# Layer 0's last product released by tiles, own queries from masked weights, own rows summed on GpSimd, and five slot fills moved into the attention ring

## The chip, the cores and the metric

One Trainium2 chip, all 8 cores running the same program. Each core holds a whole batch element (1024 rows of 128), cores 0 to 3 the first, 4 to 7 the second, and computes layer 0 and layer 1's keys and values for all 1024 rows. It then produces 256 "own" rows of the output; which 256 it is comes from the input data, not from the program. There is no traffic between cores. The metric is device time of the slowest core in microseconds. Engines: PE (TensorE matmul; PEld its weight loads), DVE (VectorE), ACT (ScalarE), POOL (GpSimd), SP (SyncE, which here issues all DMAs).

## The reference, cut to what matters

```python
xn = layernorm(x)
x  = x + L0_attn(xn) + L0_ffn(xn)      # L0_attn ends in: x2 + gelu(h @ mlp_W1 + b1) @ mlp_W2 + b2
xn = layernorm(x)                       # "the layer 1 norm" below
x  = x + L1_attn(xn) + L1_ffn(xn)

# L1_ffn(x): ordinary attention, then a mixture of 8 experts
q, k, v = heads(x @ Wq), heads(x @ Wk), heads(x @ Wv)     # 16 heads of 8
ctx  = softmax(q @ k.T / sqrt(8)) @ v
out1 = layernorm(x + (ctx @ Wo + bo)) * g1 + b1
...                                     # router, top 2 of 8 experts, second norm

# L1_attn(x): a 3-tap convolution over the rows, then attention (bf16 q, k, v)
xs = conv(x); xs = xs + xs @ pe_w.T
q, k, v = split(xs @ qkv_w.T)
...
```

"a = 0" is L1_ffn's attention (16 heads), "a = 1" L1_attn's (16 heads). Both run through one loop, the ring.

## The kernel before, in words

The order of work on every engine is written out by hand; semaphores (`S[...]`) tie the engines together. The part around the change has three stages.

**End of layer 0.** `TAIL` lists the last units: the MLP products m1 and m2 for two blocks of 512 rows. `last` (L811) computes m2 as 4 tiles of 128 rows, 8 matmul records each, and signals once for the block. DVE adds it to `x_tok` (`unit` kind "m2", L467), takes statistics of the four tiles (L379, L382) and, through ACT's square root, scales them into `stage` (`layer1_norm`, L387).

**Entry to layer 1.** PE's `keys_values(s)` (L969): for block 0 it turns `stage` around (four transposes, L795), multiplies by Wk (L978) and Wv (L998). For block 1 it first picks the core's own 256 rows out of both blocks with 16 matmuls of `stage` against `picked_ident` (L986; the identity times a 0/1 column, so one matmul gives the own rows and the others zero), then turns block 1, multiplies the own rows by Wq (L991) and block 1 by Wk (L994). Products are in float32; keys and queries are then split into three bf16 parts: ACT takes the first (L1444, L1479), DVE the other two (`split_rest`, L594 to L596). `convolve` (L599) is DVE's 3-tap convolution of one block, three instructions. Between them DVE runs, in order: split of keys 0, convolve(0), split of queries, split of keys 1, convolve(1). POOL clears two buffers meanwhile (L1612 `va[1]`, L1616 `qslot[1]`), each held back by `conv_scaled`.

**Slots and ring.** 20 slots (`SLOTS`) hold layer 1's a = 0 keys and queries spread out by selection matmuls: a key slot is 3 matmuls of 512 columns (L1015) and one ACT copy (L1458), a query slot 6 of 256 columns (L1023) and two ACT copies (L1464). The ring has 64 "peaks" per core (`peak_scores`, L1089, two matmuls; DVE's `find_peak` reduces them, L641), one "turn" for each group of 8 peaks (POOL splits the maxima into bf16 parts, L1637 to L1641; PE transposes, L1096; DVE copies to `m_t`, L648; SP sends it with two DMAs into the query slots, L1728), and 64 steps. A step is two `key_scores` (L1111, two matmuls each), two ACT exponentials of 512 columns (L1510) and `sums` (L1125, 8 records). `RING_START` is 8 peaks, turn 0 and 3 more peaks. PE puts `FILLS[i]` slot fills after its i-th item, and waits for all 20 slots and for turn 0's DMAs before the first `key_scores`. The waits and the order here are:

```python
for i, item in enumerate(RING_START):
    ring_work(*item)
    fill_slots(filled, filled + FILLS[i])
    filled += FILLS[i]
pe.wait_ge(S["lv_kept"], 2)
pe.wait_ge(S["slots_kept"], len(SLOTS))
```

`steps` (PE) and `beside` (ACT, DVE) attach other work to numbered steps: the convolved keys, values and queries at steps 2 to 6 (L1042, L1054, L1064), and at step 9 `turn_own`, which transposes the own normalised rows back (L1173) for DVE to add the bias `bo` (L625) into `xb_own`. PE works through its list strictly in order, and each group of a = 1 waits for `slots_loaded`: SP stores the convolved keys and queries to DRAM and reads them back per head (L1708 to L1719) after turn 1 and later.

Of the kernel before, what the change touches and what calls it, by code (L numbers as in the profile page):

```python
# [24 lines left out]
P = 128  # L25
# [35 lines left out]
FIRST_PAIRS = 5  # L61


AHEAD = 11
FILLS = (1, 1, 1, 1, 1, 1, 1, 4, 1, 2, 1, 2)
# [129 lines left out]
def build(nc, t, out):  # L195
    ctx = ExitStack()
    with ctx:
# [6 lines left out]
        def flat(a):  # L204
# [72 lines left out]
        picked_ident = sb("picked_ident", [P, CHUNKS * P])[:, :]  # L277
# [35 lines left out]
            "l_var l_rs l_n l_t_psum l_t_kept own_ready lk_ready lq_ready lv_ready k_hi_kept q_hi_kept k_parts_kept own_psum slots_ready slots_kept picked own_t_psum "  # L313
# [59 lines left out]
        def _(dve):  # L373
# [56 lines left out]
            def unit(kind, n, k=0):  # L430
# [30 lines left out]
                elif kind == "x2":  # L461

                    dve.wait_ge(S["av_kept"], BT * (n + 1))
                    stats(n, xn_of[n], "m_var")
                    link(v.tensor_tensor(x_tok[:, blk(n)], x_tok[:, blk(n)], xn_tok[:, blk(n)], ALU.add))
                    normalise(n, xn_of[n], n1_of[n], "m_rs", n + 1, "m_n")
                elif kind == "m2":  # L467

                    dve.wait_ge(S["m2_ready"], n + 1)
                    v.tensor_tensor(x_tok[:, blk(n)], x_tok[:, blk(n)], ps[:, bank, :], ALU.add).then_inc(S["m2_kept"], 1)  # L470
                    dve.wait_ge(S["m2_kept"], n + 1)
                    stats(n, x_of[n], "l_var")
                    if n == 0:
                        layer1_norm(0)

            def layer1_norm(s):
                if s == 0:
                    dve.wait_ge(S["glu_done"], 2 * FC)
                    normalise(s, x_of[s], lambda j: stage[:, s, tile(j)], "l_rs", s + 1, "l_n")
                else:  # L480
                    first_norm(s, x_of[s], lambda j: stage[:, s, tile(j)], 5, "l_n")
# [135 lines left out]
            split_rest(0, 0, "k_hi_kept", ps[:, 1, :], k_parts, blk(0), "k_parts_kept")  # L617
            convolve(0)
            split_rest(0, 0, "q_hi_kept", ps[:, 0, OWN:2 * OWN], q_parts, slice(0, OWN), "q_parts_kept")
            split_rest(1, 1, "k_hi_kept", ps[:, 1, :], k_parts, blk(1), "k_parts_kept")  # L620
            convolve(1)
            def add_bias():

                dve.wait_ge(S["own_t_psum"], 1)
                v.tensor_tensor(tiled(xb_own), tiled(ps[:, 6, 0:OWN]), rep("bo", OT), ALU.add).then_inc(S["xb_ready"], 1)  # L625
# [98 lines left out]
            def expert_bias():  # L724
# [5 lines left out]
            beside = {9: (add_bias,),  # L730
                      36: (lambda: heads_out(0),), 45: (expert_norm,), 47: (expert_normed,), 49: (keep_out1,),
# [11 lines left out]
            for item in RING_START:  # L743
                ring_work(*item)
# [45 lines left out]
        def _(pe):  # L790
# [21 lines left out]
            def last(bank, src, weights, ready):  # L812

                for j in range(BT):
                    for fc in range(FC):
                        ins = mm(ps[:, bank, tile(j)], src[:, fc * BLK + j * P:fc * BLK + (j + 1) * P],  # L816
                                 weights[:, fc * D:(fc + 1) * D], start=fc == 0, stop=fc == FC - 1)
                ins.then_inc(S[ready], 1)

            def unit(kind, n, k=0):  # L820
# [62 lines left out]
                elif kind == "m2":  # L883
                    pe.wait_ge(S["m1_done"], FC * (n + 1))
                    last(bank, mlp_h[n], w0[:, W0["m2"]:W0["m2"] + HID], "m2_ready")
# [82 lines left out]

            def keys_values(s):  # L969

                pe.wait_ge(landed["w1"], 16)
                pe.wait_ge(S["l_n"], s + 1)
                if s:
                    pe.wait_ge(S["m2_kept"], BLOCKS)
                if s == 0:
                    turn(0, lambda j: stage[:, 0, tile(j)]).then_inc(S["l_t_psum"], 1)
# [3 lines left out]
                else:  # L980

                    pe.wait_ge(S["picked"], CHUNKS)
                    for i in range(OT):
                        for c in range(CHUNKS):
                            n = OT * c + i
                            ins = mm(ps[:, 0, tile(i)], stage[:, n // BT, tile(n % BT)], picked_ident[:, tile(c)],  # L986
                                     start=c == 0, stop=c == CHUNKS - 1)
                    ins.then_inc(S["own_psum"], 1)
                    turn(7, lambda j: stage[:, 1, tile(j)]).then_inc(S["l_t_psum"], 1)
                    pe.wait_ge(S["own_ready"], 1)  # L990
                    mm(ps[:, 0, OWN:2 * OWN], wcol("q"), x3_own, start=True, stop=True).then_inc(S["lq_ready"], 1)  # L991
                    pe.wait_ge(S["l_t_kept"], 2)
                    pe.wait_ge(S["k_parts_kept"], 1)
# [9 lines left out]
            def fill_slots(first, end):  # L1003

                for i in range(first, end):
                    kind, s, u = SLOTS[i]
                    if i >= 2:
                        pe.wait_ge(S["slots_kept"], i - 1)
# [18 lines left out]
            for units in TAIL:  # L1027
                for u in units:
                    unit(*u)
# [6 lines left out]
            def conv_keys(s):  # L1036
# [3 lines left out]
                else:  # L1040
                    pe.wait_ge(S["fold_kept"], 1)
# [16 lines left out]
            def conv_queries():  # L1058

                pe.wait_ge(S["bv_kept"], 2)  # L1060
                pe.wait_ge(S["picked"], 2 * CHUNKS)
# [53 lines left out]
            def sums(g, s):  # L1115
# [4 lines left out]
                if s == 0 and g % GROUPS == 0:  # L1120
                    pe.wait_ge(S["lv_kept" if a == 0 else "bv_kept"], 2)
                    pe.wait_ge(S["values_set"], 2)
# [46 lines left out]
            def turn_own():  # L1169

                pe.wait_ge(S["bq_kept"], 1)
                for j in range(OT):
                    ins = nc.tensor.transpose(ps[:, 6, tile(j)], x3_own[:, tile(j)], ident)  # L1173
                ins.then_inc(S["own_t_psum"], 1)

            steps = ((2, lambda: conv_keys(0)), (3, lambda: conv_keys(1)), (4, lambda: conv_values(0)),
                     (5, lambda: conv_values(1)), (6, conv_queries), (9, turn_own), (36, lambda: gather(0)), (39, lambda: project(0, "o", "wo_ready")),
# [33 lines left out]
            pe.wait_ge(S["slots_kept"], len(SLOTS))  # L1211
# [50 lines left out]
        def _(act):  # L1262
# [212 lines left out]
            act.wait_ge(S["own_psum"], 1)  # L1475
            fn(x3_own, ps[:, 0, 0:OWN], ACT.Copy).then_inc(S["own_ready"], 1)
# [7 lines left out]
            fill_slots(FIRST_SLOTS, len(SLOTS))  # L1484
# [28 lines left out]
            def keep(g):  # L1513
                act.wait_ge(S["av_steps"], KT * (g + 1))
                if g == GROUPS:
# [3 lines left out]
            def route_exp(n, dst, src):  # L1519
# [3 lines left out]
            beside = {2: lambda: conv_keys(0), 3: lambda: conv_keys(1), 4: lambda: conv_values(0),  # L1523
                      5: lambda: conv_values(1), 6: conv_queries,
# [30 lines left out]
        def _(pool):  # L1555
# [11 lines left out]
            for c in range(CHUNKS):  # L1567
                g.tensor_scalar(picked_ident[:, tile(c)], ident, pick(c), None, ALU.mult).then_inc(S["picked"], 1)
# [33 lines left out]
            for c in range(CHUNKS):  # L1602
                g.tensor_scalar(picked_wq[:, tile(c)], w1[:, W1["qkv"]:W1["qkv"] + D], pick(c), None, ALU.mult).then_inc(
                    S["picked"], 1)

# [4 lines left out]
            pool.wait_ge(S["av_ready"], KT)  # L1610
            pool.wait_ge(S["conv_scaled"], 1)
            g.memset(va[1], 1.0).then_inc(S["values_set"], 1)  # L1612

            pool.wait_ge(S["m2_ready"], BLOCKS)
            pool.wait_ge(S["conv_scaled"], 2)
            g.memset(words(qslot[1]), 0.0).then_inc(S["slots_set"], 1)  # L1616


            chunk = lambda j: x_tok[:, j * OWN:(j + 1) * OWN]
            term = r[7][:, 3 * OWN:4 * OWN]  # L1620

            def own_rows():
                link(g.tensor_scalar(x1_own, chunk(0), pick(0), None, ALU.mult))
# [201 lines left out]
```

## Time and profile before

| | |
|---|---|
| time, median of 3 runs | 316.78 us (316.49 to 317.01) |
| the profiled execution | 316.8 us, its slowest core's span 315.0 us |
| spans of the 8 cores | 312.8 to 315.0 us |
| PE busy | 289.0 us, 92% of the span |
| ACT, DVE, POOL busy | 198.4, 193.0, 50.1 us |
| chain that ended last | PE 71%, DVE 13%, ACT 9%, issue 3%, DMA 2% |

The span is the time from the first to the last instruction of the profiled core, core 2; 1.8 us of the execution lie outside it. The chain is followed back from the last instruction, at each step to what released it. PE, the TensorE engine, is the bound in most stages, but not in the stretch from the last m2 product to the ring's first step, where the chain passes from PE to DVE and ACT and back.

### The profile page before, as it was taken

What the parts mean: (1) busy time and instruction counts of PE and PEld (TensorE: products, weight loads), DVE (VectorE), ACT (ScalarE), POOL (GpSimd) and SP (SyncE); (2) the same over time, 40 slices, a digit from 0 to 9 for tenths busy, and PEclk for the clock granted to TensorE, in tenths of its full rate; (3) what the DMA queues carried; (4) which work ended last, traced back from release to release, by engine and by line L of the source; (5) the groups of instructions that cost most, each with busy time, mean ns of one, the idle gap of its engine ahead of it and who ended that gap; (6) DMA issues with size and microseconds to landing.
All of it is one profiled execution on the core that took longest, in us unless ns stands there. A gap on an engine that the chain in (4) does not pass through costs nothing.

```text
span 315.0 us, 4777 instructions; the slowest of 8 cores (312.8 to 315.0 us)
## 1 busy us (share of the span) xinstructions
PE 289.0 (92%) x1754; PEld 163.9 (52%) x1768; DVE 193.0 (61%) x358; ACT 198.4 (63%) x366; POOL 50.1 (16%) x87
## 2 busy tenths in 40 slices
PE   7999989968999997998889799999999898989993
PEld 2555534535554555866534345543434444448993
DVE  4868994996407110445977485688888994514214
ACT  2579866754634727344467766667778889885452
POOL 0092050030005004210422610101101102000000
PEclk9999999999999999999979999999999999999998
DMA  6985010000003000062000081100100000000000
GB/s 138 321 274 128 2 62 37 0 2 0 0 0 102 0 0 1 2 205 63 1 1 0 1 256 49 19 11 4 22 5 2 2 1 3 0 2 0 3 0 17
DMA packets 11367, 13.67 MB, mean 43 GB/s; under 512 B 5192, under 2 KB 8272, under 8 KB 10960
## 3 DMA queue, kind: packets, MB, share of 16 engines
q1 hardware_dynamic: 11344, 13.37, 15.0%
q8 instruction: 14, 0.23, 0.3%
q14 instruction: 9, 0.07, 0.1%
HBM read 12.86 MB, written 0.46 MB: 42 GB/s over the span
## 4 chain that ended last, share of the span: by engine, by line
PE 71%; DVE 13%; ACT 9%; issue 3%; DMA 2%; SPq 0%; ACTq 0%; DVEq 0%
PE ps L809 14%; PE ps L1089 7%; PE ps L1111 6%; PE ps L1125 6%; ACT qk L1510 6%; PE ps L1194 5%; PE ps L816 5%; PE ps L1244 4%; PE ps L802 4%; PE ps L1015 3%; DVE neg_m L641 3%; PE ps L945 2%; PE ps L881 2%; PE ps L923 2%; DMA cst<-in_consts 2%
## 5 line engine op out<-in xcount | busy, mean ns | idle before, releaser
L641 DVE TENSOR_REDUCE neg_m<-ps 128x1 f32<-128x1024 f32 x64 | 75.9, 1221 | 19.6 <-PE ps L1089 19.4
L1510 ACT ACTIVATE qk<-ps 128x512 f32<-128x512 f32 (+1 forms) x128 | 73.1, 600 | 17.5 <-PE ps L1111 17.0
L809 PE MATMUL ps<-we,wf 128*128 128x512 f32 x128 | 57.6, 595 | 1.2 <-ACT we L1304 1.2
L809 PEld LDWEIGHTS ps<-we,wf 128*128 128x128 f32 x128 | 23.3, 190 | 26.6 <-issue 25.8
L1270 ACT ACT_TABLE_LOAD x23 | 29.5, 1283 | 1.1 <-PEq L1818 0.7
L1111 PE MATMUL ps<-qslot,kslot 128*128 128x256 bf16 x128 | 24.4, 275 | 1.3 <-issue 1.3
L1111 PE MATMUL ps<-qk,kslot 128*128 128x256 bf16 x128 | 23.0, 275 | 0.4
L1111 PEld LDWEIGHTS ps<-qslot,kslot 128*128 128x128 bf16 x128 | 10.2, 97 | 20.4 <-ACT qk L1510 8.4
L1125 PE MATMUL ps<-qk,wf 128*32 128x256 f32 x256 | 20.5, 391 | 0.0
L1546 ACT ACTIVATE qk<-ps,cols 128x256 f32<-128x256 f32 x32 | 12.9, 474 | 11.7 <-PE ps L1194 11.7
L1089 PE MATMUL ps<-kslot,qk 128*128 128x512 bf16 x58 | 17.8, 380 | 1.7 <-DVE neg_m L641 1.1
L1089 PE MATMUL ps<-kslot,qslot 128*128 128x512 bf16 x57 | 18.0, 392 | 1.4 <-ACT kslot L1458 0.9
L802 PE MATMUL ps<-big,wf 128*128 128x512 f32 x32 | 15.3, 604 | 2.6 <-issue 2.6
L1194 PE MATMUL ps<-stage_t,we 128*128 128x256 f32 x64 | 16.4, 389 | 0.0
L554 DVE TENSOR_REDUCE nm<-ps 128x1 f32<-128x128 f32 (+7 forms) x8 | 6.1, 759 | 16.6 <-PE ps L925 16.5
L765 DVE SCALAR_TENSOR_TENSOR stage<-ps,gates,stage 128x128 f32<-128x128 f32 x14 | 4.3, 347 | 19.0 <-PE ps L1244 19.0
L1244 PEld LDWEIGHTS ps<-we,qk 128*128 128x128 f32 x128 | 15.3, 192 | 0.3
L1244 PE MATMUL ps<-we,qk 128*128 128x128 f32 x128 | 15.4, 275 | 0.0
L1015 PE MATMUL ps<-big,we 128*128 128x512 bf16 x47 | 13.8, 408 | 1.5 <-DVE big L596 1.0
L1111 PEld LDWEIGHTS ps<-qk,kslot 128*128 128x128 bf16 x128 | 9.7, 98 | 10.6 <-ACT qk L1510 5.1
L1637 POOL CAST m_split<-neg_m 128x8 bf16<-128x8 f32 x8 | 1.5, 191 | 85.3 <-DVE neg_m L641 85.3
L1458 ACT ACTIVATE kslot<-ps,cst 128x512 bf16<-128x512 f32 x16 | 11.0, 688 | 5.4 <-PE ps L1015 5.2
(235 smaller groups left out, 457.8 us busy)
## 6 DMA issues: line engine op xcount, KB each, us to landing
we<-in_L_ffn_We SPq DMA_DIRECT2D x2, 1024.0 KB, 7.2
wf<-in_wf SPq DMA_DIRECT2D x1, 1280.0 KB, 17.6
rot<-in_rot SPq DMA_DIRECT2D x1, 1024.0 KB, 12.8
wf<-in_wf SPq DMA_DIRECT2D x1, 1024.0 KB, 15.5
w<-in_w SPq DMA_DIRECT2D x1, 960.0 KB, 10.1
we<-in_sel_k SPq DMA_DIRECT2D x1, 768.0 KB, 5.3
we<-in_sel_q SPq DMA_DIRECT2D x1, 768.0 KB, 5.1
w<-in_w SPq DMA_DIRECT2D x1, 580.0 KB, 12.3
```

What stands on the lines that cost most here:

```text
L641: v.tensor_reduce(neg_m[:, g % 2, at:at + 1], pair, AX.X, ALU.max, negate=True).then_inc(S["ring_free"], 1)
L802: ins = mm(ps[:, b, :], wf[:, WF[w] + fc * P:WF[w] + (fc + 1) * P], xn_t[:, blk(n)], start=True, stop=True)
L809: ins = mm(ps[:, bank, :], wf[:, at:at + P], src[:, blk(fc)], start=fc == 0, stop=fc == FC - 1)
L816: ins = mm(ps[:, bank, tile(j)], src[:, fc * BLK + j * P:fc * BLK + (j + 1) * P], weights[:, fc * D:(fc + 1) * D], start=fc == 0, stop=fc ...
L1015: ins = mm(ps[:, bank, :], sel_k[:, at:at + P], k_parts[:, part, blk(s)], start=part == 0, stop=part == PARTS - 1)
L1089: ins = mm(ps[:, bank + f, :], qslot[a][:, own_slot(h), tile(qt)], kslot[a][:, h // 2, blk(f)], start=True, stop=True)
L1111: ins = mm(ps[:, score_bank(n), pair * OWN:(pair + 1) * OWN], kslot[a][:, h // 2, tile(s)], qslot[a][:, own_slot(h), :], start=True, stop= ...
L1125: ins = mm(ps[VW * i:VW * (i + 1), 7, 0:OWN], va[a][:, s, GH * (g % GROUPS) + i, :], probs_of(a, step, (i % 2) * 2 * OWN + (i // 2) * OWN, ...
L1194: ins = mm(ps[:, 2 * (e % 2) + half, m * OWN:(m + 1) * OWN], we1[:, at:at + P], o1_t, start=True, stop=True)
L1244: ins = mm(ps[:, bank, tile(j)], qk[:, e % 2, fc * OWN + j * P:fc * OWN + (j + 1) * P], we2[:, at:at + D], start=fc == 0, stop=fc == FC - 1)
L1270: nc.scalar.add_instruction(mybir.InstLoadActFuncSet(name=nc.get_next_instruction_name(), act_func_set_id=TABLES[name], ins=[], outs=[]))
L1510: fn(probs_of(a, step, par * 2 * OWN, 2 * OWN), ps[:, score_bank(n), :], ACT.Exp, scale=HEAD_SCALE[a]).then_inc(S["probs_done"], 1)
```

## The change

What it does, in order of time:

- m2 of block 1 is signalled tile by tile, its tiles alternating between two PSUM banks; DVE adds, takes statistics and aggregates each tile by itself (`last_rows`), and the norm is signalled by tiles.
- The transposes of block 0's norm are issued before m2 of block 1 instead of behind it.
- `picked_ident` and its 16 matmuls go. `own_wq` is Wq times the 0/1 column, one copy for each of 4 chunks; own queries are 4 products of 256 columns that accumulate over all chunks.
- DVE's order becomes: split keys 0, split queries, split keys 1, convolve(0), then peaks, with convolve(1) ahead of turn 0's copy. POOL's clears move behind its first and second `split`.
- `turn_own` and its addition go; POOL sums the own normalised rows and adds `bo`, 8 instructions, behind `split(0)`.
- Five fills (4 key slots, 1 query slot) leave the ring's start and follow steps 0 to 4, through PSUM bank 6. The convolved keys, values and queries move from steps 2 to 6 to steps 5 to 9.
- SP loads the expert weights after turn 1 instead of turn 0; `load_conv(0)` moves behind turn 2.

```diff
-FILLS = (1, 1, 1, 1, 1, 1, 1, 4, 1, 2, 1, 2)
+FILLS = (1, 1, 1, 1, 1, 1, 1, 3, 0, 1, 1, 0)
+UNFILLED = len(SLOTS) - RING_FILLS            # RING_FILLS = 5
...
+            def last_rows(bank):
+
+                for j in range(BT):
+                    row = x_of[1](j)
+                    dve.wait_ge(S["m2_ready"], 2 + j)
+                    v.tensor_tensor(row, row, ps[:, 3 if j % 2 else bank, tile(j)], ALU.add).then_inc(S["m2_kept"], 1)
+                    dve.wait_ge(S["m2_kept"], 2 + j)
+                    link(v.bn_stats(st[:, 1, j, :], row))
+                    ins = v.bn_aggr(mv[:, 1, j, :], st[:, 1, j, :])
+                ins.then_inc(S["l_var"], 1)
...
             split_rest(0, 0, "k_hi_kept", ps[:, 1, :], k_parts, blk(0), "k_parts_kept")
+            split_rest(0, 1, "q_hi_kept", ps[:, 0, OWN:2 * OWN], q_parts, slice(0, OWN), "q_parts_kept")
+            split_rest(1, 0, "k_hi_kept", ps[:, 1, :], k_parts, blk(1), "k_parts_kept")
             convolve(0)
...
             for item in RING_START:
+                if item == ("turn", 0):
+                    convolve(1)
                 ring_work(*item)
...
-            def last(bank, src, weights, ready):
+            def last(bank, src, weights, ready, other=None):
 
                 for j in range(BT):
+                    if other and j >= 2:
+                        pe.wait_ge(S["m2_kept"], j)
...
-                    pe.wait_ge(S["picked"], CHUNKS)
-                    for i in range(OT):
-                        for c in range(CHUNKS):
-                            n = OT * c + i
-                            ins = mm(ps[:, 0, tile(i)], stage[:, n // BT, tile(n % BT)], picked_ident[:, tile(c)],
-                                     start=c == 0, stop=c == CHUNKS - 1)
-                    ins.then_inc(S["own_psum"], 1)
-                    turn(7, lambda j: stage[:, 1, tile(j)]).then_inc(S["l_t_psum"], 1)
-                    pe.wait_ge(S["own_ready"], 1)
-                    mm(ps[:, 0, OWN:2 * OWN], wcol("q"), x3_own, start=True, stop=True).then_inc(S["lq_ready"], 1)
+                    normed_turned(1)
                     pe.wait_ge(S["l_t_kept"], 2)
+                    for c in range(CHUNKS):
+                        ins = mm(ps[:, 0, OWN:2 * OWN], own_wq[:, tile(c)], x3_t[:, c * OWN:(c + 1) * OWN], start=c == 0,
+                                 stop=c == CHUNKS - 1)
...
-            for units in TAIL:
-                for u in units:
-                    unit(*u)
+            for u in [*TAIL[0], *TAIL[1]]:
+                unit(*u)
+            normed_turned(0)
+            for u in TAIL[2]:
+                unit(*u)
...
-            steps = ((2, lambda: conv_keys(0)), (3, lambda: conv_keys(1)), (4, lambda: conv_values(0)),
-                     (5, lambda: conv_values(1)), (6, conv_queries), (9, turn_own), ...
+            steps = (*((n, lambda n=n: fill_slots(UNFILLED + n, UNFILLED + n + 1)) for n in range(RING_FILLS)),
+                     (5, lambda: conv_keys(0)), (6, lambda: conv_keys(1)), (7, lambda: conv_values(0)),
+                     (8, lambda: conv_values(1)), (9, conv_queries), ...
...
-            pe.wait_ge(S["slots_kept"], len(SLOTS))
+            pe.wait_ge(S["slots_kept"], UNFILLED)
...
                 split(n)
                 if n == 0:
-                    own_rows()
+                    clear_values()
+                    pool.wait_ge(S["l_n"], 1 + BT)
+                    link(own_rows(xb_own, flat(stage)))
+                    pool.wait_ge(landed["rows"], 16 * NDMA["rows"])
+                    g.tensor_tensor(tiled(xb_own), tiled(xb_own), rep("bo", OT), ALU.add).then_inc(S["xb_ready"], 1)
+                if n == 1:
+                    clear_queries()
+                    pool.wait_ge(S["m2_kept"], 1 + BT)
+                    own_rows(x1_own, x_tok).then_inc(S["x1_own_ready"], 1)
```

## Rows read from the trace of the kernel before

**Rows 1.** Spans and granted TensorE clock of the cores.
```profile
core 2: 315.0 us, clock 0.992
core 4: 313.2 us, clock 0.995
core 6: 314.9 us, clock 0.992
```
**Rows 2.** Windows, core 2: us, PE, PEld, DVE, ACT, POOL busy (xcount), clock, DMA share, GB/s.
```profile
146.00:150.00 4.00, 2.61 (x16) 1.84 (x15) 3.53 (x15) 2.00 (x4) 0.00 (x0) 1.00 0.01 2
157.00:160.00 3.00, 1.33 (x5) 0.45 (x6) 2.55 (x4) 2.38 (x5) 1.80 (x1) 0.96 0.01 3
160.00:163.00 3.00, 3.00 (x8) 1.03 (x7) 1.79 (x2) 1.81 (x2) 0.00 (x0) 0.50 0.00 0
```
**Rows 3.** Timeline, core 2, layer 0's end to first peak: start, us, what, idle before.
```profile
141.26 1.11 DVE L387 TENSOR_SCALAR stage<-big,mv,rs 128x128 f32<-128x128 f32 x4 [1.56 <-POOL rs L1579]
141.89 3.81 PE L816 MATMUL ps<-w,qk 128*128 128x128 f32 x32 [0.87 <-ACT qk L1318]
...
148.32 1.11 DVE L387 TENSOR_SCALAR stage<-big,mv,rs 128x128 f32<-128x128 f32 x4
...
149.54 2.02 PE L986 MATMUL ps<-picked_ident,stage 128*128 128x128 f32 x16 [0.70 <-issue]
...
151.74 3.51 POOL L1612 MEMSET big<- 128x4096 bf16 x1 [10.60 <-DVE big L603]
...
153.26 0.42 DVE L594 TENSOR_TENSOR stage<-ps,big 128x256 f32<-128x256 f32 x1
153.72 1.68 DVE L595 CAST big<-stage 128x256 bf16<-128x256 f32 x1
...
155.78 0.68 DVE L594 TENSOR_TENSOR stage<-ps,big 128x512 f32<-128x512 f32 x1
...
157.57 0.48 DVE L603 TENSOR_SCALAR big<-big,cols 128x512 f32<-128x512 f32 x1
...
159.47 0.79 PE L1089 MATMUL ps<-kslot,qslot 128*128 128x512 bf16 x2 [0.87 <-ACT kslot L1458]
```
**Rows 4.** Timeline, core 0, the ring's start.
```profile
159.74 9.14 DVE L641 TENSOR_REDUCE neg_m<-ps 128x1 f32<-128x1024 f32 x8 [0.48 <-PE ps L1089]
...
176.41 1.19 ACT L1464 ACTIVATE qslot<-ps 48x512 bf16<-48x512 f32 x2
...
177.71 0.60 PE L1111 MATMUL ps<-qslot,kslot 128*128 128x256 bf16 x4 [1.33 <-issue]
```
**Rows 5.** Chain of waits, core 2: start, us, what.
```profile
163.48 0.43 PE ps L1089 x2
163.91 0.65 PE ps L1015 x3
```
**Rows 6.** Timeline, core 2, the ring's first steps, PE.
```profile
183.78 0.64 PE L1125 MATMUL ps<-qk,wf 128*32 128x256 f32 x8
...
185.32 0.64 PE L1125 MATMUL ps<-qk,wf 128*32 128x256 f32 x8
...
188.25 0.64 PE L1125 MATMUL ps<-qk,wf 128*32 128x256 f32 x8
...
196.58 1.99 PE L1064 MATMUL ps<-big,rot 128*128 128x256 f32 x8
...
203.46 0.44 PE L1173 MATMUL ps<-cst,big 128*128 128x128 f32 x2
```
**Rows 7.** Timeline, core 2, turn 0's DMAs and the first peak of a = 1.
```profile
173.03 1.66 SPq L1728 DMA_DIRECT2D qslot<-m_t  x2
...
214.03 0.59 PE L1089 MATMUL ps<-kslot,qk 128*128 128x512 bf16 x2
```
**Rows 8.** Windows, core 2 (columns as in rows 2).
```profile
175.00:175.50 0.50, 0.50 (x4) 0.24 (x3) 0.21 (x1) 0.46 (x1) 0.40 (x2) 1.00 0.03 6
212.50:213.50 1.00, 0.95 (x13) 0.43 (x11) 0.68 (x2) 0.76 (x2) 0.00 (x0) 1.00 0.10 16
```

More of the change, by code:

```diff
@@ L480, in layer1_norm @@
                 else:
-                    first_norm(s, x_of[s], lambda j: stage[:, s, tile(j)], 5, "l_n")
+                    dve.wait_ge(S["sd_ready"], 5)
+                    link(v.reciprocal(rs[:, s, :], sd[:, s, :]))
+                    for j in range(BT):
+                        v.tensor_scalar(stage[:, s, tile(j)], x_of[s](j), mv[:, s, j, 0:1], rs[:, s, j:j + 1], ALU.subtract,
+                                        ALU.mult).then_inc(S["l_n"], 1)
             ones = one_col[:, 0:1].to_broadcast([P, BLK])
@@ L884, in unit @@
                     pe.wait_ge(S["m1_done"], FC * (n + 1))
-                    last(bank, mlp_h[n], w0[:, W0["m2"]:W0["m2"] + HID], "m2_ready")
+                    if n:
+                        pe.wait_ge(S["p_t_kept"], KT)
+                    last(bank, mlp_h[n], w0[:, W0["m2"]:W0["m2"] + HID], "m2_ready", 3 if n else None)
             pe.wait_ge(S["consts"], 2)
@@ L967, in _, with normed_turned @@
             weigh(KT - 1)
+            def normed_turned(s):
+                for j in range(BT):
+                    pe.wait_ge(S["l_n"], s + 1 + (j if s else 0))
+                    ins = nc.tensor.transpose(ps[:, (0, 7)[s], tile(j)], stage[:, s, tile(j)], ident)
+                ins.then_inc(S["l_t_psum"], 1)
             def keys_values(s):
                 pe.wait_ge(landed["w1"], 16)
-                pe.wait_ge(S["l_n"], s + 1)
-                if s:
-                    pe.wait_ge(S["m2_kept"], BLOCKS)
                 if s == 0:
-                    turn(0, lambda j: stage[:, 0, tile(j)]).then_inc(S["l_t_psum"], 1)
                     pe.wait_ge(S["l_t_kept"], 1)
@@ L1040, in conv_keys @@
                 else:
+                    pe.wait_ge(S["slots_kept"], len(SLOTS))
                     pe.wait_ge(S["fold_kept"], 1)
@@ L1167, in gated_bias @@
                 ins.then_inc(S["bias_psum"], 1)
[L1169 to L1174, printed above, removed]
-            steps = ((2, lambda: conv_keys(0)), (3, lambda: conv_keys(1)), (4, lambda: conv_values(0)),
-                     (5, lambda: conv_values(1)), (6, conv_queries), (9, turn_own), (36, lambda: gather(0)), (39, lambda: project(0, "o", "wo_ready")),
+            steps = (*((n, lambda n=n: fill_slots(UNFILLED + n, UNFILLED + n + 1)) for n in range(RING_FILLS)),
+                     (5, lambda: conv_keys(0)), (6, lambda: conv_keys(1)), (7, lambda: conv_values(0)),
+                     (8, lambda: conv_values(1)), (9, conv_queries), (36, lambda: gather(0)), (39, lambda: project(0, "o", "wo_ready")),
                      (49, turn_out1), (51, route), (58, turn_gates), (60, gated_bias),
@@ L1521, in route_exp @@
                 fn(dst, src, ACT.Exp).then_inc(S["route_exp"], 1)
-            beside = {2: lambda: conv_keys(0), 3: lambda: conv_keys(1), 4: lambda: conv_values(0),
-                      5: lambda: conv_values(1), 6: conv_queries,
+            beside = {**{n: lambda n=n: fill_slots(UNFILLED + n, UNFILLED + n + 1) for n in range(RING_FILLS)},
+                      5: lambda: conv_keys(0), 6: lambda: conv_keys(1), 7: lambda: conv_values(0),
+                      8: lambda: conv_values(1), 9: conv_queries,
                       53: lambda: route_exp(1, tk[:, 2, :], tk[:, 0, :]),
@@ L1604, in _ @@
                     S["picked"], 1)
+            for c in range(CHUNKS):
+                g.tensor_scalar(own_wq[:, tile(c)], wcol("q"), pick(c), None, ALU.mult).then_inc(S["picked"], 1)
             pool.wait_ge(S["h2_ready"], BLOCKS * FC)
```

74 lines of the change are left out of this document (35 added, 39 removed).

## The prediction

> **What bounds the kernel now.** I read the cores' spans first, then the clock by windows, then the timeline of the stretch that the diff touches, and last the chain.
>
> The spans fall into two groups. Cores 2 and 6 need 315.0 and 314.9 us, the slowest of the others 313.2 [rows 1]. The windows say where: on core 2 the granted clock is 1.00, in 160 to 163 us it is 0.50, half speed, 1.2 GHz in place of 2.4. Just before, in 157 to 160, PE was busy 1.33 of 3 us [rows 2]. So about 1.8 us (315.0 - 313.2) of the reported time are PE at half speed while the ring starts, behind a stretch in which it had little to do. The profiled execution's own time is 316.8 against a span of 315.0, so 1.8 lie outside; it stands 0.02 above the median of the runs.
>
> From the last m2 product to the first `key_scores` no one engine is the bound: the chain passes PE, DVE, ACT, DVE, PE and each handover counts in full. At the ring's start DVE and PE are level: 8 reductions back to back take 9.14, 1.14 each [rows 4], and a peak with a key fill 0.43 + 0.65 = 1.08 of PE [rows 5]. From the first step on PE is the bound: steps follow each other at 185.32 - 183.78 = 1.54 [rows 6].
>
> **The change part by part**, first on a core with full clock.
>
> *End of layer 0 and entry to layer 1* (times of core 2) [rows 3]. Block 0's transposes now stand ahead of m2. They need the norm that ends at 141.26 + 1.11 = 142.37; m2 could start at 141.89 before. With about 0.5 for the transposes m2 starts at 142.9, 1.0 later: a cost, and it also leaves PE idle that long. It ends at 141.89 + 3.81 + 1.0 = 146.7. Before, the last block's norm was complete at 148.32 + 1.11 = 149.43, 3.73 behind m2's end. By tiles, three quarters of addition, statistics and aggregation lie under m2 (a tile of m2 is 3.81/4 = 0.95, DVE's three small instructions some 0.7; this, root and reciprocal are my estimates, out of the 3.73 that hold them). Left are the last tile's 0.7, root and reciprocal 0.6, the scaling 1.11: 2.4. Norm at 149.1, a gain of 0.3. The signals by tile hide three of the four transposes.
>
> The own-row product of 2.02 goes, its copy too. The own queries, one product before, become four of 256 columns; the same shape for the convolved queries takes 1.99 [rows 6]. Norm 149.1, transpose and copy 0.9, four products 2.0, copy 0.4: query part at 152.4 against 153.16 by the split's start at 153.26 [rows 3], so 0.75 gained. The split's middle instruction, a cast of 256 columns, took 1.68, as it ran beside POOL's clear, and ended at 155.40 just behind the clear's end, 151.74 + 3.51 = 155.25; on the same engine 256 columns from PSUM took 0.42 at 153.26 under the same clear. With the clear moved away I take 0.35 for the cast, 1.3 gained. The Trainium skill (SBUF — State Buffer, "Who interferes with whom") has VectorE and GpSimd share one port pair under an exclusive lock; by that rule the whole excess goes, and the trace agrees: the cast ends 0.15 behind the clear. The split then no longer holds back keys 1: that split started at 155.78 and can start when Wk's product and ACT's copy are through, at about 153.8. Behind it the chain to the first peak (159.47) is as before. Gain of this part: 1.8. Low end 1.2 (ACT's two query copies of 1.19 in all sit in front of slot 2's copy and eat some), high end 2.2.
>
> *Ring start* (core 0) [rows 4]. Before: first reduction at 159.74, first `key_scores` at 177.71. After, on the same clock less 1.8: first reduction 157.95, eighth ends 167.1. POOL's five small instructions and signals take 1.4 (rows of the convolution, 0.48 for the first [rows 3], now run beside them on DVE, 2.05 in all, and end at 169.15, ahead of which turn 0's copy can't run). PE: turn 0 at 168.5 (0.2), peak 0.43, fill 0.65, peak 0.43, fill of the last query slot 0.75, so 171.0; ACT's two copies of it 1.19: 172.3; first `key_scores` at 172.4. The other gate are turn 0's DMAs: issued at 173.03 [rows 7], their last data moved in 175.0 to 175.5 [rows 8], so 2.5 behind the copy; copy at 169.35, through at 171.9. That is earlier than 172.4, by little. Before it was 177.71, so 5.3 earlier, 3.5 of it from this stage: five fills less on PE and ACT. For the small POOL instructions slowed by the convolution beside them I take off 0.3: 3.2. Ends 2.0 (POOL held through the whole convolution) and 3.6.
>
> *Steps 0 to 4.* What left comes back where PE is the bound. Four key fills of 0.65 [rows 5] and a query fill of 0.75 are 3.35. The nearest row for such an insertion: the step with the convolved keys takes 188.25 - 185.32 = 2.93, less 1.54 and the second peak's 0.43 is 0.96 for a product of 0.86 [rows 6], so 0.1 over the work for both handovers, and ACT's copy costs nothing more. Here ACT has 1.2 of exponentials and 0.69 of copy in a step of 2.2, covered; step 4's query copy, 1.2 + 1.19 against 2.3, just so. I take 3.45. Low end 3.2; high end if ACT's copies (4 x 0.69 + 1.19 = 3.95) all stood on the path: 7.4. `turn_own` goes at 0.44 in the row [rows 6], 0.3 off the path. The moved convolution work costs the same at its new steps. Net cost 3.15.
>
> *Under cover.* POOL's summing of own rows (8 instructions, an estimate of 7 us) starts at about 172 and is wanted at step 7, where ACT now waits for it in front of keeping group 0's sums, with `sums` of group 1 queued behind: step 7 is past 190. `split(1)` waits behind it on POOL, ready near 180, wanted at turn 1 in step 4, near 184. The masked Wq is made 40 us ahead. SP holds turn 1's DMAs ahead of the weights, and the weights are wanted only at the experts. `load_conv(0)` behind turn 2 has the slot of `load_conv(1)` before, whose last data moved in 212.5 to 213.5 [rows 8]; the first peak of a = 1 ran at 214.03 [rows 7]. Cover 0.5; without it what is missing stalls the ring one for one, up to some 1.5.
>
> Sum at full clock: 1.8 + 3.2 - 3.15 = 1.85 gained.
>
> *The clock.* The thin stretch before the fall shrinks: between 153 and 157.7 PE now has slots and peak 0 with gaps of 0.4 and 0.8. Two thinner ones appear: 141.0 to 142.4, and 148.7 to 150.0 with only transposes in it. But 146 to 150 before held 2.61 busy of 4 and the clock stayed at 1.00 [rows 2]. I take it that no core falls. Then the slowest span is 313.2 - 1.85 = 311.35, and with 1.8 outside 313.15. The Trainium skill (TensorE: Matmul & The Clock Gate, Part 1) says that the low clock is the default and activity lifts it; by that alone nothing says that idle time at another place is safer, and a fall that stays would give 315.0.
>
> **Rivals.**
> (a) *The clock still falls on some core.* For: two of eight cores show it now, m2 is made to wait 1.0. Against: the thinnest stretch fills up. 315.0 - 1.85 + 1.8 = 314.95.
> (b) *The start gives less.* Turn 0's copy waits for convolution(1), and POOL's split for its port; or POOL's clear, right behind `split(0)` and 3.51 long, holds turn 0's copy until about 172.2, so the DMAs end at 174.7 and `key_scores` starts 2.3 later than worked out. For: the cast of rows 3. Against: 0.42 at 153.26, an instruction with an input from PSUM, as the copy has, was not held. 315.4 with the clear's whole price, 314.3 with half.
> (c) *ACT's copies don't hide in steps 0 to 4.* Each step becomes a closed loop of PE fill, ACT copy, exponential, `key_scores`. It decides from 1.2 + 0.69 over the step's length on. Price 3.95: the gain of 1.85 turns into a loss of 2.1, 317.1 at full clock and 318.9 with the fall: slower. Against: the convolved keys' step has 0.60 to 0.69 of such a copy and shows 0.1.
> (d) *Nothing moves.* What is pulled ahead is given back at `load_conv(0)` or another wait behind turn 2: stall of 1.5 there and a fall that stays: 316.4.
>
> **How the numbers follow.** Forecast 313.1: 0.52. (a) 0.22. (b) 0.13. (c) 0.07. (d) 0.06. The range: the likeliest case's parts give 312.1 to 314.2, (a) and (b) reach 315.5; I say 312.2 to 315.7, which leaves out (c), (d) and a tail. Within 0.2% (316.15 to 317.4, about what a measurement of this kernel can tell from no change) lie (d) and the full-clock part of (c): 0.08. Slower 0.07. Faster 0.85.
>
> **What would show it.** m2's first record about 1.0 behind ACT's last gelu; last norm tile some 2.4 behind m2's end; no 16-record product; the query cast near 0.35; the first peak 1.8 earlier; eight reductions in 9.1 to 9.2 and the first `key_scores` 14.5 behind the first reduction, released by the query slot's copy; steps 1 to 4 at 2.2, and 2.6 with a second peak; PE from step 11 on as before, 1.85 earlier; clock 1.00 in every window on every core up to the experts. Wrong if the chain in steps 0 to 4 goes by ACT, if turn 0's copy takes microseconds, if PE waits for a DMA at the first peak of a = 1, or if a window with clock 0.50 is anywhere in the slowest core.

## The result and the profile after

| | median (runs) | us outside the slowest span, profiled run |
|---|---|---|
| before | 316.97 (12) | 1.8 |
| after | 315.85 (12) | 1.7 |

The ratio is 0.9967, 95% interval 0.9952 to 0.9982: faster by 1.1 us, where 3.7 were forecast. The time also lies 0.15 above the range. Single runs of after, of four kernels below and of before took 333 to 359 us with cores at a lower clock; the medians contain them, which moves none by more than 0.1, and the ratios leave them out. The kernel once more, on the chip of the first experiments:

> The changed kernel once more, on the chip of the next three, so that each can be set beside it. All theories: some 0.3% below the kernel before, 315.9 us where that has 317.0; a window at clock 0.5 to 0.7 in 170 to 174 us on about half the cores; on odd cores the first peak of a = 1 released by the DMA kslot<-kb_dram.

It took 315.91 beside 316.93 for before, ratio 0.9973 (0.9959 to 0.9988).

The first thing to read is again the list of cores, now of after: span and granted clock.

```profile
core 0: 313.4 us, clock 0.995
core 1: 313.0 us, clock 1.000
core 2: 312.0 us, clock 1.000
core 3: 314.4 us, clock 0.995
core 4: 313.0 us, clock 0.991
core 5: 312.3 us, clock 0.996
core 6: 313.5 us, clock 0.990
core 7: 312.8 us, clock 1.000
```

Before, two cores stood 1.7 above the rest [rows 1]. Now the cores lie between 312.0 and 314.4, and no group stands apart. The windows of cores 3, 0 and 5, in this order (us, PE, PEld, DVE, ACT, POOL busy, clock, DMA share, GB/s), show the reason:

```profile
166.00:170.00 4.00, 2.35 (x10) 0.62 (x8) 3.67 (x5) 2.98 (x5) 1.93 (x4) 1.00 0.00 0
170.00:174.00 4.00, 3.62 (x14) 1.80 (x15) 2.30 (x3) 0.69 (x1) 3.88 (x4) 0.65 0.01 2
...
166.00:170.00 4.00, 1.97 (x10) 0.53 (x9) 3.11 (x5) 2.43 (x4) 2.37 (x6) 1.00 0.00 0
170.00:174.00 4.00, 4.00 (x15) 1.93 (x15) 2.55 (x3) 0.69 (x1) 4.00 (x2) 0.57 0.01 2
...
166.00:170.00 4.00, 1.97 (x10) 0.55 (x9) 3.10 (x5) 2.42 (x4) 2.38 (x6) 1.00 0.00 0
170.00:174.00 4.00, 3.10 (x20) 1.71 (x20) 3.60 (x4) 1.87 (x3) 4.00 (x2) 1.00 0.01 2
```

In what follows, a fall is a stretch in which a core's granted clock is at half speed. The clock of 160 to 163 is 1.00 on every core: the fall of [rows 2] is gone. It is at 0.57 to 0.65 in 170 to 174 instead, on cores 0, 3, 4 and 6. The pair of cores 0 and 5 is worth a second look: in the window ahead PE was busy 1.97 us with 10 records on both, and one fell to half speed and the other didn't. (The mean of 0.996 of core 5 has another source: its clock is 0.64 in 309 to 312, where PE is busy 0.00.) From the first peak to the first `key_scores` the four cores without a fall took 16.28 us, all to within 0.01; those with one took 17.44 to 17.97.

The timeline of core 3 of after, from the end of layer 0 to turn 0 (start, us, what, idle before and its releaser; of this and the later timelines only some rows are shown):

```profile
141.56 1.11 DVE L389 TENSOR_SCALAR stage<-big,mv,rs 128x128 f32<-128x128 f32 x4 [1.55 <-POOL rs L1594]
142.74 0.66 PE L993 MATMUL ps<-cst,stage 128*128 128x128 f32 x4 [1.40 <-DVE stage L389]
143.23 3.74 PE L833 MATMUL ps<-w,qk 128*128 128x128 f32 x32
148.41 1.12 DVE L499 TENSOR_SCALAR stage<-big,mv,rs 128x128 f32<-128x128 f32 x4
150.69 1.97 PE L1009 MATMUL ps<-big,own_wq 128*128 128x256 f32 x8 [0.78 <-ACT big L1456]
153.57 0.29 DVE L614 CAST big<-stage 128x256 bf16<-128x256 f32 x1
157.93 0.59 PE L1111 MATMUL ps<-kslot,qslot 128*128 128x512 bf16 x2 [0.87 <-ACT kslot L1474]
...
167.69 0.48 DVE L622 TENSOR_SCALAR big<-big,cols 128x512 f32<-128x512 f32 x1
167.84 0.37 POOL L1656 CAST m_split<-neg_m 128x8 bf16<-128x8 f32 x1 [26.38 <-DVE neg_m L655]
168.20 0.75 DVE L624 SCALAR_TENSOR_TENSOR big<-big,cols 128x512 f32<-128x512 f32 x1
168.29 0.72 POOL L1657 TENSOR_TENSOR m_rest<-neg_m,m_split 128x8 f32<-128x8 f32 x1
168.99 0.75 DVE L626 SCALAR_TENSOR_TENSOR big<-big,cols 128x512 f32<-128x512 f32 x1
169.08 0.71 POOL L1658 CAST m_split<-m_rest 128x8 bf16<-128x8 f32 x1
169.87 0.20 POOL L1659 TENSOR_TENSOR m_rest<-m_rest,m_split 128x8 f32<-128x8 f32 x1
170.13 0.19 POOL L1660 CAST m_split<-m_rest 128x8 bf16<-128x8 f32 x1
170.38 0.23 PE L1118 MATMUL ps<-ident_b,m_split 128*24 128x128 bf16 x1 [1.86 <-POOL m_split L1660]
170.38 3.51 POOL L1631 MEMSET big<- 128x4096 bf16 x1
170.64 0.21 DVE L662 COPY m_t<-ps 24x128 bf16<-24x128 bf16 x1 [0.90 <-PE ps L1118]
...
207.95 0.42 SPq L1744 DMA_DIRECT2D qk<-qb_dram  x1
...
211.35 0.45 SPq L1746 DMA_DIRECT2D kslot<-kb_dram  x1
...
213.41 0.60 PE L1111 MATMUL ps<-kslot,qk 128*128 128x512 bf16 x2 [0.44 <-DMA kslot<-kb_dram]
```

*Entry to layer 1.* m2 starts 1.67 behind the start of block 0's scaling (143.23 - 141.56), against 0.63 before [rows 3]: the 1.04 of waiting that was forecast. From m2 to the first peak it is 14.70, before 17.58 (159.47 - 141.89). Net 1.83 gained.

*Turn 0.* Five tiny POOL instructions make turn 0's operand. Two took 0.20 and 0.19; the three beside the convolution took 0.37, 0.72 and 0.71. Add start and length: they end at 168.21, 169.01 and 169.79, and the DVE instruction beside each ends at 168.17, 168.95 and 169.74. Each POOL instruction ends 0.04 to 0.06 behind the DVE instruction, whether that took 0.48 or 0.75, so I read it as held until that one ends, not as slowed. The split takes 2.54 (167.84 to 170.38), and PE stands idle for 1.86 at its end, ahead of turn 0. This idle stretch is the one ahead of the clock's fall.

*a = 1.* At 213.41 PE waits 0.44 for a slot of keys from DRAM. Only the odd cores wait there (0.37 to 0.44). This peak needs the eight DMAs of `load_conv(0)`, and on an odd core SP issues them some 0.49 apart, the first here at 207.95, the eighth at 211.35.

### The profile page after: what moved, and what is told of

Same layout as the page of the kernel before. It is cut to its first block, busy times and chain, and to the rows that moved or that the text cites. A ratio compares the mean times of both kernels' runs of the same rounds, so it can differ in the third digit from the quotient of the medians.

```text
span 314.4 us, 4775 instructions; the slowest of 8 cores (312.0 to 314.4 us)
## 1 busy us (share of the span) xinstructions
PE 287.7 (92%) x1756; PEld 162.9 (52%) x1756; DVE 192.7 (61%) x360; ACT 196.7 (63%) x365; POOL 57.2 (18%) x95
## 4 chain that ended last, share of the span: by engine, by line
PE 67%; DVE 15%; ACT 8%; issue 3%; DMA 3%; SPq 2%; POOL 1%; DVEq 0%; ACTq 0%; POOLq 0%
PE ps L824 14%; PE ps L1111 6%; DVE neg_m L655 6%; PE ps L1133 6%; ACT qk L1524 5%; PE ps L1146 5%; PE ps L1210 5%; PE ps L833 5%; PE ps L1260 4%; PE ps L817 4%; PE ps L965 2%; PE ps L943 2%; DMA cst<-in_consts 2%; PE ps L869 2%; PE ps L1034 2%
## 5 line engine op out<-in xcount | busy, mean ns | idle before, releaser
L1111 PE MATMUL ps<-kslot,qk 128*128 128x512 bf16 x64 | 19.1, 380 | 1.6 <-DVE neg_m L655 1.1
L1111 PE MATMUL ps<-kslot,qslot 128*128 128x512 bf16 x64 | 19.6, 391 | 1.1 <-ACT kslot L1474 0.9
```

The costliest lines, as they stand in the source:

```text
L1111: ins = mm(ps[:, bank + f, :], qslot[a][:, own_slot(h), tile(qt)], kslot[a][:, h // 2, blk(f)], start=True, stop=True)
```

## The experiments

Every number "from the rows" is a difference of two starts in the timeline of the profiled run. On cores without a fall such numbers agree within 0.05, except the last stretch of the odd cores, which spreads more (138.55 to 138.83 in e3_warm). e0_after, e1_conv_later, e2_load0 and e3_warm ran on one chip, the others on a second, each beside before. The columns are the stretches into which the sum of the prediction falls; the last two are for even and odd cores.

| kernel | median | m2 to first peak | first peak to first `key_scores` | from there to the end |
|---|---|---|---|---|
| before | 316.97 | 17.58 | 18.60; 20.30 with fall | 135.2, 135.2 |
| after | 315.85 | 14.71 | 16.28; to 17.97 with fall | 138.0, 138.65 |
| e1_conv_later | 314.17 | 14.70 | 15.06 | 138.7, 139.25 |
| e2_load0 | 315.82 | 14.71 | 16.28; to 17.8 with fall | 138.0, 138.2 |
| e3_warm | 314.73 | 14.71 | 16.28 | 138.05, 138.6 |
| e4_fills_back | 315.93 | 14.71 | 19.69 | 135.7, 136.2 |
| e5_fill_ahead | 314.35 | 14.71 | 15.82 | 138.1, 138.7 |
| e6_three | 313.64 | 14.71 | 14.77 | 138.75, 138.95 |
| e7_turns_behind | 315.56 | 15.58 | 16.27; to 17.9 with fall | 138.0, 138.6 |
| e8_before_warm | 315.43 | 17.50 | 18.61 | 135.2, 135.2 |
| e9_pieces | 312.65 | 14.71 | 14.72 | 138.1, 138.3 |
| e10_pieces_turns | 312.42 | 15.58 | 14.73 | 138.1, 138.25 |

**The clock in after.** Eight products that nobody reads, in the idle time ahead of turn 0's wait.

```diff
             def turn_maxima(g):
+                if g == 0:
+                    for _ in range(8):
+                        mm(ps[:, 6, :], ident_b[:, :], kslot[0][:, 0, 0:BLK], start=True, stop=True)
                 pe.wait_ge(S["m_split_ready"], g + 1)
```

> Eight matmuls of 512 columns into an unused bank (some 1.7 us) stand on PE ahead of its wait for split(0), where it is idle 1.86 us; they compute nothing that is used. Theory A (the clock falls because PE has little to do ahead of turn 0): the windows at 170 to 174 us show clock 1.00 on every core, key_scores starts about 3.8 us behind turn 0 everywhere (5.3 now on cores whose clock fell), and the slowest core loses its 1.4 us: 314.5 us. Rival B: the clock falls all the same, or the time stays at 315.9.

314.73, ratio 0.9939 (0.9918 to 0.9959), 1.18 below after on the same chip. The windows of core 3 (columns as above):

```profile
166.00:170.00 4.00, 3.70 (x17) 1.41 (x17) 3.03 (x5) 2.31 (x4) 2.49 (x6) 1.00 0.00 0
170.00:174.00 4.00, 3.10 (x20) 1.72 (x19) 3.66 (x4) 1.93 (x4) 4.00 (x2) 1.00 0.01 2
```

Nothing was taken away and work was added, and all eight spans lie in 311.8 to 312.3. The idle time ahead of turn 0 is the cause of the fall, and the fall costs 1.2 of the median.

**The clock in before.** The same medicine for the fall of [rows 2].

```diff
+                    if i == 2:
+                        busy(4)
                     bank = slot_bank(i)
...
             def peak_scores(n):
+                if n == 0:
+                    busy(4)
```

> The kernel before with eight matmuls of 512 columns into an unused bank, four ahead of the third slot fill and four ahead of the first peak, where PE waits; they compute nothing that is used. Theory A (the fall at 160 us in the kernel before comes from the thin stretch in front of it and costs 1.8 us in the slowest core): no window at 0.5, 315.2 us, so that the change is worth 0.5 us where neither kernel's clock falls. Rival: 317.0 as before.

315.43, ratio 0.9959 (0.9945 to 0.9973): before's fall costs 1.45 of 316.88, the median of before beside it on the same chip. The windows of core 2, which had 0.50 in [rows 2]:

```profile
157.00:160.00 3.00, 2.89 (x14) 1.12 (x13) 2.52 (x5) 2.38 (x5) 1.80 (x1) 1.00 0.01 3
160.00:163.00 3.00, 3.00 (x15) 1.37 (x14) 3.00 (x3) 2.60 (x4) 0.00 (x0) 1.00 0.00 0
```

The two kernels can now be compared at full clock: 315.43 against 314.73. These medians come from two chips, and the intervals of the two ratios overlap, so the times alone don't fix the difference; the rows of the odd cores, summed up under point 3 of the next section, give the same 0.7. So the change is worth 0.7, where the sum said 1.85; and it trades a fall of 1.45 for one of 1.18, where the forecast had one of 1.8 go and none come.

**The fills alone.** The five slot fills back at the start, all else as in after.

```diff
-RING_FILLS = 5
+RING_FILLS = 0
-FILLS = (1, 1, 1, 1, 1, 1, 1, 3, 0, 1, 1, 0)
+FILLS = (1, 1, 1, 1, 1, 1, 1, 4, 1, 2, 1, 2)
```

> The changed kernel with all 20 slot fills in the ring's start again, in the places of the kernel before; the rest of the change stays, convolve(1) ahead of turn 0's copy too. Theory A (the fills left PE without work ahead of turn 0): 4 fills stand ahead of turn 0, PE's idle time there shrinks to under 0.7 us, no core's clock falls at 170 us, key_scores starts 17 to 18 us behind the first reduction (16.1 in the changed kernel with full clock) and the first steps give 3.4 us back: at full clock 1 us better than the changed kernel's 312.5 or as good, and the slowest core without the fall: 314.3 to 315.0 us. Rival B (moving the fills is a gain by itself, as 3.2 less 3.15 plus covers): slower than the changed kernel, 316.5.

315.93, ratio 0.9984 (0.9967 to 1.0001): no clear gain over before, and above the expected 314.3 to 315.0. From the rows the start grows by 3.41 (16.28 to 19.69) and what follows shrinks by 2.35, so the move of the fills is worth 1.06 at full clock. Start and steps are nearly a trade, and the difference between two large terms decides. No window of this kernel's start shows a fall; PE's idle time ahead of turn 0 is 0.98. Without the fills' move the rest of the change stands at 315.93 against 315.43 of e8_before_warm: what layer 0's end gives (1.83), the ring's start takes back through the held POOL instructions (19.69 against 18.60) and through the steps (0.5 on even cores, 1.0 on odd).

**The held POOL instructions.** The convolution of block 1 moved from ahead of turn 0's copy to step 2.

```diff
-            beside = {36: (lambda: heads_out(0),), ...
+            beside = {2: (lambda: convolve(1),), 36: (lambda: heads_out(0),), ...
...
-                if item == ("turn", 0):
-                    convolve(1)
                 ring_work(*item)
```

> convolve(1) moves from in front of turn 0's copy to DVE's step 2. Theory A (port and clock): POOL's five instructions of split(0), 2.5 us beside the convolution, go back to the 1.3 us of the kernel before; turn 0 on PE follows 1.2 us earlier, PE's idle time ahead of it shrinks from 1.86 to about 0.7 us, and the clock no longer falls at 170 us on most cores (it falls on 4 of 8 now). Gain of 1.2 us on a core with full clock, 2.5 us in the slowest core: 313.5 us. Rival B (the clock falls for another reason, or the first key_scores has another gate): split 1.3 us but the time within 0.5 us of the changed kernel's 315.9. Rival C (fills in the steps eat what the start gives): same, 315.5 to 315.9.

314.17, ratio 0.9923 (0.9903 to 0.9944), 0.7 above the expected 313.5. Core 1, the timeline:

```profile
168.01 0.19 POOL L1654 CAST m_split<-neg_m 128x8 bf16<-128x8 f32 x1 [26.38 <-DVE neg_m L655]
168.28 0.21 POOL L1655 TENSOR_TENSOR m_rest<-neg_m,m_split 128x8 f32<-128x8 f32 x1
168.56 0.19 POOL L1656 CAST m_split<-m_rest 128x8 bf16<-128x8 f32 x1
168.83 0.20 POOL L1657 TENSOR_TENSOR m_rest<-m_rest,m_split 128x8 f32<-128x8 f32 x1
169.09 0.19 POOL L1658 CAST m_split<-m_rest 128x8 bf16<-128x8 f32 x1
169.34 0.23 PE L1116 MATMUL ps<-ident_b,m_split 128*24 128x128 bf16 x1 [0.64 <-POOL m_split L1658]
```

All five are at 0.19 to 0.21, the split takes 1.33, PE's idle time is 0.64 in place of 1.86, and no core falls. The start is 1.22 shorter; 0.65 of it comes back, as at step 2 the convolution (2.05 in one piece) holds up the reductions of later peaks (the rows are under "The three together"): the fourth interval between steps is 2.88 in place of 2.20.

A DVE instruction of this convolution was not held in turn where POOL only writes: in before, block 0's convolution ran in part under a clear that lasted from 151.74 to 155.25, and this row of core 2 has the usual length.

```profile
152.44 0.75 DVE L607 SCALAR_TENSOR_TENSOR big<-big,cols 128x511 f32<-128x511 f32 x1
```

**The DMAs of a = 1.** `load_conv(0)` back ahead of turn 1's weights.

```diff
                     store_conv()
-                elif g == 2:
                     load_conv(0)
+                elif g == 2:
                     load_conv(1)
```

> load_conv(0) goes back behind the stores of turn 1's place on SP, ahead of turn 2's DMAs; nothing else. Theory A: the wait of the first peak of a = 1 for kslot<-kb_dram on the odd cores (0.4 to 0.7 us in the profile) goes, even cores unchanged; as the slowest core is as a rule one whose clock fell, and half of those are odd, the time falls by 0.2 to 0.5 us, to 315.5. Rival: turn 2's DMAs, now 2 us later, stall group 2's key_scores at step 15: slower by up to 1 us.

315.82, ratio 0.9965 (0.9952 to 0.9978), beside 315.91: not to be told apart in time, since in the profiled run cores 1, 4 and 7 fell, and core 7 has the longest span. The rows tell it: the odd cores' last stretch is 138.2 in place of 138.65, the even ones' unchanged, and the first peak of a = 1 waits for no slot. The rival that the expectation named shows too, on the odd cores alone. Core 3:

```profile
210.20 0.11 PEld L1133 LDWEIGHTS ps<-qslot,kslot 128*128 128x128 bf16 x2 [0.59 <-DMA qslot<-m_t]
```

Turn 2's DMAs now stand behind `load_conv(0)` and come late for the first `key_scores` of group 2. The step there ends up 0.17 later than on an even core, which is nearly all of the 0.2 by which the odd cores still trail.

**Another way to fill the gap.** `FILLS` says how many slots are filled behind each item of the ring's start. One key fill moves from behind turn 0, the eleventh entry, to ahead of it, the eighth; their number stays. The last fill, a query slot, thereby moves one place forward.

```diff
-FILLS = (1, 1, 1, 1, 1, 1, 1, 3, 0, 1, 1, 0)
+FILLS = (1, 1, 1, 1, 1, 1, 1, 4, 0, 1, 0, 0)
```

> Of the three fills that follow turn 0 or peak 8 and 9, one moves ahead of turn 0 and the query slot's fill one place forward: FILLS ends 4, 0, 1, 0, 0. Convolution as in the changed kernel. Theory A (clock): PE's idle time ahead of turn 0 falls from 1.86 to about 1.2 us, the clock falls on fewer cores; the query copy on ACT ends 0.65 to 1.0 us earlier, then the DMAs of turn 0 are the gate. Gain 0.5 us at full clock, with fewer falls 315.0 us. Rival: the fall stays as frequent, 315.4.

314.35, ratio 0.9926 (0.9906 to 0.9946), better than expected. The fill lies in the time in which PE waited for POOL (0.98 idle ahead of turn 0 in place of 1.86), so less is left behind turn 0, the start is 0.46 shorter and, again, no core falls. Less idle time at this place is enough.

**The three together.**

> convolve(1) at DVE's step 2, load_conv(0) ahead of turn 2's DMAs, and the fill moved ahead of turn 0, all three together. If the three prices add: 314.17 of the convolution alone, less 0.5 for the odd cores' wait at the first peak of a = 1, less 0.5 for the fill: 313.2 us. If the slowest core is set by something else (a late DMA of turn 0): 313.8 to 314.1.

313.64, ratio 0.9905 (0.9884 to 0.9925), 0.4 above the expectation. The timeline of core 2, around the fourth interval:

```profile
179.78 0.48 DVE L622 TENSOR_SCALAR big<-big,cols 128x512 f32<-128x512 f32 x1
179.93 0.37 POOL L1654 CAST m_split<-neg_m 128x8 bf16<-128x8 f32 x1 [0.72 <-DVE neg_m L655]
181.08 0.75 DVE L626 SCALAR_TENSOR_TENSOR big<-big,cols 128x512 f32<-128x512 f32 x1
181.37 0.64 PE L1144 MATMUL ps<-qk,wf 128*32 128x256 f32 x8
183.02 0.11 PEld L1109 LDWEIGHTS ps<-kslot,qslot 128*128 128x128 bf16 x2 [0.32 <-DVE neg_m L655]
184.25 0.22 PE L1116 MATMUL ps<-ident_b,m_split 128*24 128x128 bf16 x1 [0.40 <-DVE neg_m L655]
184.26 0.64 PE L1144 MATMUL ps<-qk,wf 128*32 128x256 f32 x8
```

From 181.37 to 184.26 are 2.89, with two waits of PE for DVE's reductions in it, behind the convolution. With the convolution in one piece part of the stall has moved here.

**The convolution in pieces.** Its first instruction (`tensor_scalar`) ahead of peak 0, its second at step 2, its third at step 4, on top of e6_three.

```diff
-            beside = {2: (lambda: convolve(1),), 36: ...
+            beside = {2: (lambda: convolve(1, (1,)),), 4: (lambda: convolve(1, (2,)),), 36: ...
...
+                if item == ("peak", 0):
+                    convolve(1, (0,))
                 ring_work(*item)
```

> As e6_three, but convolve(1) in its three instructions: the first (0.48 us) ahead of peak 0, where DVE is idle 0.55 us, the second at step 2, the third at step 4. In e6_three step 4 takes 2.89 us, 2.20 in the changed kernel: 0.7 us that PE waits for DVE behind the whole convolution. If that is the only price of the place, step 4 is back at 2.2 and the time at 312.9 us; rival: POOL's split(1), at the same time as the second instruction, is slowed and turn 1 late by 0.3 to 0.7 us: 313.3 to 313.6.

312.65, ratio 0.9874 (0.9850 to 0.9898), spans 310.0 to 311.0. The steps of core 2, one row of PE each:

```profile
178.72 0.64 PE L1149 MATMUL ps<-qk,wf 128*32 128x256 f32 x8
181.34 0.64 PE L1149 MATMUL ps<-qk,wf 128*32 128x256 f32 x8
183.54 0.65 PE L1149 MATMUL ps<-qk,wf 128*32 128x256 f32 x8
```

The fourth interval is 2.20 (183.54 - 181.34): the slack of one step holds one piece of 0.75, not 2.05. The rival, turn 1 late behind a held `split(1)`, doesn't show: one of its POOL instructions was held (0.64), and the interval stayed at 2.20.

**m2's wait.** The transposes of block 0 behind m2's block 1, the other way round from the change.

```diff
             for u in [*TAIL[0], *TAIL[1]]:
                 unit(*u)
-            normed_turned(0)
             for u in TAIL[2]:
                 unit(*u)
+            normed_turned(0)
```

> The changed kernel with block 0's transposes behind the last m2 product again; nothing else. m2 then starts 1.04 us earlier against the last gelu, and the last norm with it, but the transposes, ACT's copy and Wk's and Wv's products for block 0 now lie between m2 and block 1's transposes. Theory A (m2's wait of 1.04 us is a cost of the change): the first peak comes 0.5 to 1.0 us earlier against the gelu, the time 0.5 us less. Theory B (the products for block 0 take the room that the norm leaves, and are late now): first peak within 0.2 us, the time the same, 315.9 us.

315.56, ratio 0.9964 (0.9950 to 0.9978), on another chip than e0_after, and four cores fell again, so the rows must say it. m2 starts 0.59 behind the start of the scaling in place of 1.67, and the last scaling 5.90 behind it in place of 6.85. But the first peak comes 16.17 behind it against 16.37: 0.2 is left of 1.0. Block 0's transposes and products, pushed behind m2, hold up PE, and the last block's transposes start 7.44 behind the scaling's start, before 7.35. m2's wait cost next to nothing. With e9_pieces:

> e9_pieces and the transposes behind m2 (e7_turns_behind) together: the gains add, so e9_pieces less what e7_turns_behind shows, 312.9 us if that is nothing, 312.4 if it is 0.5.

312.42, ratio 0.9869 (0.9847 to 0.9890), the fastest kernel here, 4.3 below before. It is 0.23 below e9_pieces; with four runs each, whose times overlap, that rests on the rows, which have the 0.2 of e7_turns_behind again.

## Why the prediction was wrong

1. **The clock (the step "I take it that no core falls").** This is the larger failure. The fall of before did go. But the prediction looked for thin stretches in layer 0's end, and passed by the one that its own part on the ring's start makes: with five fills gone, PE has nothing between its last fill and turn 0. Its own sum has POOL's 1.4 between the last reduction and turn 0 with no fill left to run under it; with the held instructions PE's idle time is 1.86. The runs give 1.18 for the new fall and 1.45 for the old, where the forecast had 1.8 and 0. So 0.3 came of 1.8. Rival (a), a fall on some core, came true, but behind a stretch that neither it nor "Two thinner ones appear" names. In one of the 12 runs of after no core's span was above 312.7, and it took 314.45: the same kernel at full clock.
2. **Ring start, 3.2 forecast, 2.32 measured.** The term that failed is POOL's five instructions: 1.4, and 0.3 more for the convolution beside them, where 2.54 were measured. The prediction saw the mechanism, and 2.32 lies inside its own ends of 2.0 and 3.6: "POOL held through the whole convolution" is its low end, and rival (b) has it too. But it sized the likely case at 0.3, with no row for that figure, although its own row of a DVE cast held until a POOL clear ended shows the whole time being lost. The Trainium skill (SBUF — State Buffer, "Who interferes with whom") also says that a DVE instruction with two SBUF inputs contends with a GpSimd instruction that reads SBUF, though not with one that only writes. The trace agrees with both halves: the second and third held instruction read SBUF (`neg_m`, `m_split`, `m_rest`) beside a SCALAR_TENSOR_TENSOR with two inputs there; and under the clear of [rows 3], which only writes, the SCALAR_TENSOR_TENSOR at 152.44 (its row stands under e1_conv_later) took 0.75 as elsewhere. The first held instruction (0.37) stood beside a TENSOR_SCALAR, which has one such tensor, and ended 0.04 behind it all the same. The rest of this stage was as worked out: turn 0 to the first `key_scores` 3.83, forecast 3.9. Rival (b)'s copy behind POOL's new clear can be struck: it took 0.21 at 170.64 inside a clear of 3.51.
3. **`load_conv(0)`, "cover 0.5".** The cover was read on core 2, where SP issues the DMAs of `load_conv` 0.37 apart. On cores 1, 3, 5 and 7 it is 0.49, in both kernels. The first peak of a = 1 needs the first eight, and the eighth follows the first by 3.40 on core 3 of after (211.35 - 207.95) and by 2.61 on core 2, so it comes 0.8 later. The cover itself was some 0.2 and not 0.5: on the even cores without a wait this peak starts 2.24 behind the issue of the eighth DMA, on the odd ones, which that DMA releases, 1.99 to 2.06. The stretch to the end is up to 0.65 longer on the odd cores than on the even ones, and e2_load0 takes 0.45 of it away. The odd cores set the end: 1.83 + 2.32 - 3.45 = 0.70, and 0.7 is what e3_warm against e8_before_warm measured.
4. **Right in the main.** Layer 0's end and the entry: 1.83, forecast 1.8, with m2's start 1.04 late (1.0), the last norm ending 2.56 behind m2's end (2.4), and the query cast at 0.29 (0.35). One piece of it was too large: ACT's copy of the queries ended 11.51 behind the start of block 0's scaling, before 11.90, so 0.4 was gained where 0.75 was forecast. That the sum came out to 0.03 is in part luck, as 1.8 was taken where the two pieces made 2.05. The steps: their first eleven intervals sum to 27.43 against 24.61, so 2.82, forecast 3.15, and ACT's copies were hidden. Rival (c) is out.

At full clock the sum missed by 1.15: 0.9 at the ring's start, 0.6 on the odd cores, less 0.35 at the steps. The clock missed by 1.5. The rivals had each of these by itself, (a) with 314.95, (b) with 314.3 and (d) in part, and the range ended where (a) or (b) ended alone; two of them together lie beyond it.

What stays open: why one core falls and another with the same busy time doesn't and why the odd cores issue more slowly.

## What to carry to other kernels

When work is taken off an engine's path, list where that engine now stands idle, ahead of every wait left behind it, before saying that its clock holds; a few products that nobody reads in that gap cost nothing here and told in one run whether the gap mattered. A short chain of tiny GpSimd instructions can be stretched to the length of the VectorE instructions beside it, here from 1.33 to 2.54: keep those away from it, and spread them by single instructions over steps with slack. Read a cover on the core with the least of it, not on the one that happens to be slowest.

## What the runs showed of the hardware

- POOL's 128x8 instructions took 0.19 to 0.21 by themselves and 0.37 to 0.73 under VectorE's TENSOR_SCALAR of 0.48 or SCALAR_TENSOR_TENSOR of 0.75, and ended 0.04 to 0.06 behind it. In e9_pieces, one that started 0.15 behind such an instruction's start took 0.64. Beside VectorE's reductions from PSUM they kept 0.19 and 0.20 (e6_three, core 2, 181.96 and 182.23).
- TensorE idle for 1.86 us ahead of turn 0 was followed by half speed on 14 of 32 cores in four profiled runs (after 4 of 8, e0_after 3, e2_load0 3, e7_turns_behind 4). With 0.98 (e4_fills_back, e5_fill_ahead), 0.64 (e1_conv_later) or 0.14 (e3_warm) in its place it was on no core.
- SP issued the same DMA every 0.49 us on odd cores and every 0.37 us on even ones, in before and after alike (0.45 and 0.32 for each instruction).
